# A first pass of a graph kernel with four groups of edges an iteration instead of five

## The diff under test

An iteration takes four groups: two dense, as before, and two gathered. Gathered rows come in units of two chunks over four slots instead of units of four over three slots. There are 101 iterations instead of 81, and each turns one tile of x into its part of `x_part` instead of two. The places of the gathered windows and the groups' first nodes move from spare columns of `meta` to tiles of their own, so VectorE reads its window registers from two rows, 18 values instead of 19. The buffers for splitting x into parts are three instead of four.

```diff
-GROUPS0 = 5
+GROUPS0 = 4
 DENSE = 2
 SPARSE = GROUPS0 - DENSE
...
-UNIT = 4
+UNIT = 2
...
-SLOTS0 = 3
-XBUF = 4
+SLOTS0 = 4
+XBUF = 3
...
-    XPAD = NPAD
+    XPAD = max(NPAD, NB0 * P)
...
+        base_all = carve0((NB0 + 1) * GROUPS0).rearrange("p (b k) -> p b k", k=GROUPS0)
+        win_s = carve0((NB0 + 1) * SPARSE)[0:1, :].bitcast(I32).rearrange("p (b k) -> p b k", k=SPARSE)
...
-                        sp.wait_ge(s_tt, c * HALVES + (h + 1))
-                        sp.dma_start(x_tile, x_pad[bass.ds((b + TILE2 * h) * P, P), :]).then_inc(s_tile, 16)
+                    sp.wait_ge(s_tt, c + 1)
+                    sp.dma_start(x_tile, x_pad[bass.ds(b * P, P), :]).then_inc(s_tile, 16)
...
-                            if j % 5 == 0 and j // 5 < UH:
-                                gathered_sums(c, UH * ph + j // 5)
-                            if j == 2:
-                                turn_x(c, ph)
-                            if j == 8:
-                                x_product(c, ph)
+                            if j % (STEPS // UH) == 0:
+                                gathered_sums(c, UH * ph + j // (STEPS // UH))
+                            if ph == 0 and j == 2:
+                                turn_x(c)
+                            if ph == 0 and j == 8:
+                                x_product(c)
...
-            def load_windows(at):
-                _, values = nc.values_load_multi_w_load_instructions(
-                    meta[0:1, 1, bass.ds(at + DCH, NWIN)].bitcast(I32), engines=[mybir.EngineType.DVE],
-                    min_val=0, max_val=NPAD, skip_runtime_bounds_check_because="windows are kept within 0 and NPAD")
+            def load_windows(b):
+                why = "windows are kept within 0 and NPAD"
+                values = []
+                for row in (win_d[0:1, bass.ds(b, 1), :], win_s[0:1, bass.ds(b, 1), :]):
+                    values += nc.values_load_multi_w_load_instructions(
+                        row.rearrange("p a k -> p (a k)"), engines=[mybir.EngineType.DVE],
+                        min_val=0, max_val=NPAD, skip_runtime_bounds_check_because=why)[1]
                 return values
```

More of the change, by code:

```diff
@@ L86, in graph_kernel @@
     HALF = NT // HALVES
-    XPAD = NPAD
+    XPAD = max(NPAD, NB0 * P)
     assert NT % HALVES == 0 and HALF * SPAN <= 512 and DCH * SPAN + SPARSE * WIN <= 2 * P
-    assert NG0 - NG <= min(SPARSE, AHEAD) and NG0 + DENSE <= META_G
+    assert max(AHEAD, DENSE) <= GROUPS0
     assert all(g % GROUPS0 >= DENSE for g in range(FULL, NG))
-    assert NB0 <= NT <= 2 * NB0 and GROUPS0 <= CHUNKS0 - DCH - DCH - SPARSE
+    assert NT <= NB0 and NG0 == NG and 2 * DCH <= CHUNKS0
     x_pad = nc.dram_tensor("x_pad", (XPAD, C), F32, kind="Internal").ap()
@@ L283, in graph_kernel @@
         win_d = by_block[0:1, :, DCH:2 * DCH].bitcast(I32)
-        win_s = by_block[0:1, :, 2 * DCH:2 * DCH + SPARSE].bitcast(I32)
         NWIN = DCH + SPARSE
-        base_all = by_block[:, :, CHUNKS0 - GROUPS0:CHUNKS0]
-        assert 2 * DCH + SPARSE <= CHUNKS0 - GROUPS0
         raw_dst = acc[:, 0:CH * BATCH].bitcast(I32).rearrange("g (c e) -> g c e", c=CH)
@@ L428, in graph_kernel @@
         UH = UNITS0 // HALVES
-        TILE2 = NT - NB0
         assert HALVES * UH * UNIT <= SLOTS * UNITS and UH == SLOTS0 and UNITS % UNIT == 0
@@ L647, in inverse_deviations @@
                     nc.gpsimd.tensor_tensor(rstd[:, b % STATS, :], rstd[:, b % STATS, :], minus_half[:, 0:BT], ALU.pow).then_inc(s_rstd, 1)
-            pool.wait_ge(s_tst, end0 * (16 * HALVES) + 16)
+            pool.wait_ge(s_tst, end0 * 16 + 16)
             pool.wait_ge(p0.done, 1)
@@ L716, in _, with turn_x, x_product @@
             zero16 = zeros[:, :].bitcast(BF16)
-            def turn_x(c, h):
-                pe.wait_ge(s_tile, c * (16 * HALVES) + 16 * (h + 1))
-                pe.wait_ge(s_to, c * HALVES + (h + 1))
+            def turn_x(c):
+                pe.wait_ge(s_tile, (c + 1) * 16)
+                pe.wait_ge(s_to, c + 1)
                 pe.sem_inc(s_gate)
                 nc.tensor.transpose(psum[:, 5, 0:P], x_tile, ident[:, :]).then_inc(s_tt, 1)
-            def x_product(c, h):
-                pe.wait_ge(s_tc, c * HALVES + (h + 1))
+            def x_product(c):
+                pe.wait_ge(s_tc, c + 1)
                 nc.tensor.matmul(psum[:, 5, P:P + C], xt_tile, wd_t[:, :], start=True, stop=False)
@@ L838, in table_products @@
                 last.then_inc(s_ab, 1)
-            pe.wait_ge(s_to, end0 * HALVES + 1)
+            pe.wait_ge(s_to, end0 + 1)
             pe.sem_inc(s_gate)
@@ L1005, in _ @@
                         copy_counts(c * (HALVES * STEPS) + (RING + STEPS + ph * STEPS + j + 1), (ph + 1) % HALVES, j)
-                        if j == 3:
-                            act.wait_ge(s_tt, c * HALVES + (ph + 2))
+                        if ph == 0 and j == 3:
+                            act.wait_ge(s_tt, c + 2)
                             nc.scalar.activation(xt_tile, psum[:, 5, 0:P], ACT.Copy).then_inc(s_tc, 1)
-                        if j == 9:
-                            act.wait_ge(s_tu, c * HALVES + (ph + 1))
-                            act.wait_ge(s_tst, c * (16 * HALVES) + 16 * (ph + 1))
+                        if ph == 0 and j == 9:
+                            act.wait_ge(s_tu, c + 1)
+                            act.wait_ge(s_tst, (c + 1) * 16)
                             nc.scalar.activation(u_tile, psum[:, 5, P:P + C], ACT.Copy).then_inc(s_to, 1)
-                            act.wait_ge(s_to, c * HALVES + (ph + 2))
-                            act.dma_start(x_part[bass.ds((b + TILE2 * ph) * P, P), :], u_tile).then_inc(s_tst, 16)
-                        if ph == HALVES - 1 and j == 12:
+                            act.wait_ge(s_to, c + 2)
+                            act.dma_start(x_part[bass.ds(b * P, P), :], u_tile).then_inc(s_tst, 16)
+                        if ph == HALVES - 1 and j == 14:
                             act.wait_ge(p0.used, c * UNITS0 + 2 * UNITS0)
@@ L1164, in _ @@
             chunk_base = by_block[:, 0:NB0, 0:DCH]
-            nc.vector.memset(by_block[0:1, 0:1, DCH:DCH + NWIN].bitcast(I32), 0)
+            nc.vector.memset(by_block[0:1, 0:1, DCH:2 * DCH].bitcast(I32), 0)
             nc.vector.memset(dst_ext[:, NG * UNITS:META_G * UNITS], -float(NEVER // 4))
@@ L1168, in _ @@
             nc.vector.memset(sums0_sb, 0.0)
-            nc.vector.memset(by_block[:, 0:1, CHUNKS0 - GROUPS0:CHUNKS0], 0.0)
             chain(nc.vector.tensor_scalar(win_d[:, 1:NB0 + 1, :], chunk_base[0:1, :, :], float(NPAD), None, ALU.min))
@@ L1179, in _ @@
             dve.wait_ge(s_pp, 2)
-            nc.vector.memset(base_f[:, NG:NG0], float(NEVER))
             chain(nc.vector.tensor_scalar(base_f[:, 0:NG], psum[:, 6, 0:NG], float(NPAD), None, ALU.min))
@@ L1183, in _ @@
             base_by_block = base_f.rearrange("p (b k) -> p b k", k=GROUPS0)
-            nc.vector.tensor_copy(base_all[:, 1:NB0 + 1, :], base_by_block)
-            nc.vector.tensor_scalar(win_s[:, 1:NB0 + 1, :], base_by_block[0:1, :, DENSE:GROUPS0], float(NPAD), None, ALU.min)
             nc.vector.tensor_reduce(span1[0:1, 1:2], psum[0:1, 7, P:2 * P], AX, ALU.max)
@@ L1246, in _ @@
             nc.vector.memset(ones16, 1.0)
+            nc.vector.memset(base_all[:, 0, :], 0.0)
+            nc.vector.memset(win_s[:, 0, :], 0)
+            nc.vector.tensor_copy(base_all[:, 1:NB0 + 1, :], base_by_block)
+            chain(nc.vector.tensor_scalar(win_s[:, 1:NB0 + 1, :], base_by_block[0:1, :, DENSE:GROUPS0], float(NPAD), None, ALU.min))
             CHAIN0 = 6
@@ L1266, in make_nodes @@
             def make_nodes(at, value):
-                base = meta[0:WIN, 1, bass.ds(at + (CHUNKS0 - GROUPS0), GROUPS0)]
+                base = base_all[0:WIN, bass.ds(at, 1), :].rearrange("w a k -> w (a k)")
                 linked(nc.vector.tensor_scalar(node_i, base, lane[0:WIN, :], None, ALU.add), value)
@@ L1334, in _ @@
                     made0 = c * CHAIN0
-                    w = load_windows(b * CHUNKS0)
-                    make_nodes(b * CHUNKS0, made0 + 4)
+                    w = load_windows(b)
+                    make_nodes(b, made0 + 4)
                     for ph in range(HALVES):
@@ L1340, in _ @@
                         for j in range(STEPS):
-                            if j % 5 == 0 and j // 5 < UH:
-                                make_onehot0(c, b, UH * ph + j // 5)
+                            if j % (STEPS // UH) == 0:
+                                make_onehot0(c, b, UH * ph + j // (STEPS // UH))
                             if (ph * STEPS + j) % 5 == 1 and (ph * STEPS + j) // 5 < GROUPS0:
@@ L1357, in _ @@
                 nc.vector.tensor_copy(base_all[:, 0, :], base_all[:, NB0, :])
-                nc.vector.tensor_copy(by_block[0:1, 0, DCH:DCH + NWIN].bitcast(I32),
-                                      by_block[0:1, NB0, DCH:DCH + NWIN].bitcast(I32)).then_inc(s_win0, 1)
```

(4 more changed lines are left out.)

## The computation

```python
# L0, layer one: N = 12500 nodes, 412500 edges sorted by dst, 128 channels
x1 = x @ W1.T + b1
x2 = x @ W2.T
deg = segment_sum(ones, dst)[:, None]
agg = segment_sum(x2[src], dst)             # sum of the neighbours' rows
x = layernorm(x + (x1 - x2) * deg + agg)
# L1, layer two: an edge MLP gives weights, then a normalised convolution
h = gelu(concat(x[row], x[col]) @ mlp_w1 + mlp_b1)
ew = sigmoid(h @ mlp_w2 + mlp_b2)
...
x = layernorm(x + segment_sum(xt[row] * norm, col) + conv_b)
```

## The kernel as it stood

| what | value |
|---|---|
| median of 3 runs | 8486.6 us |
| profiled execution, time and span | 8485.29 us, 8483.5 us |
| TensorE matmul busy | 6187.0 us (73%) |
| VectorE busy | 4596.3 us (54%) |
| GpSimd busy | 6307.2 us (74%) |
| first pass gathers (L632) | 1944 |
| L632 in the chain that ended last | 6% of the span |

### Profiler output for the unedited kernel

One profiled execution on the slowest core, in us unless ns is written; L12 is line 12 of the kernel. 1 busy time (PEld: TensorE's weight loads), 2 busy tenths in 40 slices (PEclk: granted clock), 3 DMA queues, 4 the chain that ended last, 5 costly groups with the idle time before them and its releaser, 6 DMA issues.

```text
span 8483.5 us, 215056 instructions
## 1 busy us (share of the span) xinstructions
PE 6187.0 (73%) x64860; PEld 5347.6 (63%) x64860; DVE 4596.3 (54%) x19938; ACT 2554.9 (30%) x6005; POOL 6307.2 (74%) x6512
## 2 busy tenths in 40 slices
PE   4999998898896666666666666666666667777776
PEld 4888887787886555555555555555555556666665
DVE  7777777777777333333333333333333377777777
ACT  3444444444444222222222222222222211111112
POOL 6777777777774777777777777777777777777775
PEclk7999999999998555555555555555555589999999
DMA  3222222222226444444444444444444466666664
GB/s 114 61 61 61 60 60 60 61 61 60 61 60 146 113 114 113 113 112 113 114 113 113 112 113 114 112 113 113 113 114 112 109 174 178 177 178 178 177 178 137
DMA packets 903948, 942.65 MB, mean 111 GB/s; under 512 B 301996, under 2 KB 744230, under 8 KB 903658
## 3 DMA queue, kind: packets, MB, share of 16 engines
q0 software_dynamic: 261520, 544.21, 23.2%
q1 hardware_dynamic: 353577, 254.51, 10.7%
q10 hardware_dynamic: 288818, 143.56, 6.0%
HBM read 769.12 MB, written 175.69 MB: 111 GB/s over the span
## 4 chain that ended last, share of the span: by engine, by line
POOL 51%; issue 28%; PE 11%; DVE 6%; DMA 2%; DVEq 2%; ACT 1%; POOLq 0%; SPq 0%; ACTq 0%
POOL arena L620 44%; POOL arena L632 6%; PE psum L798 4%; PE psum L748 3%; PE psum L734 2%; DVE arena L1300 1%; DVEq L1312 1%; DMA arena<-in_x_dram,idx 1%; PE psum L758 1%; DVE arena L1299 1%; DVE acc L1322 1%; ACT y_all L1029 0%; ACT arena L994 0%; PE psum L726 0%; DVE acc L1136 0%
## 5 line engine op out<-in xcount | busy, mean ns | idle before, releaser
L620 POOL DMA_INDIRECT arena<-table,idx x4444 | 4264.2, 960 | 1382.2 <-issue 1353.4
L632 POOL DMA_INDIRECT arena<-in_x_dram,idx x1944 | 1884.3, 969 | 620.6 <-issue 593.2
L862 PE MATMUL psum<-ident,arena 128*40 128x128 f32 x3248 | 760.6, 414 | 1177.5 <-DVE arena L1226 1177.5
L1491 DVE TENSOR_TENSOR arena<-psum,arena 128x512 f32<-128x512 f32 x404 | 279.4, 692 | 2246.8 <-DMA arena<-table,idx 2239.7
L994 ACT ACTIVATE arena<-psum 128x294 bf16<-128x294 f32 x2608 | 1087.0, 417 | 1312.9 <-PE psum L734 1177.0
L870 PE MATMUL psum<-arena 40*128 40x64 f32 x6464 | 1399.7, 407 | 0.4
L798 PE MATMUL psum<-arena,y_all 128*128 128x96 bf16 x15876 | 1391.8, 211 | 0.0
L870 PEld LDWEIGHTS psum<-arena 40*128 40x128 f32 x6464 | 1344.8, 316 | 44.5 <-ACT arena L1062 14.2
L862 PEld LDWEIGHTS psum<-ident,arena 128*40 128x40 f32 x3248 | 436.4, 144 | 1378.8 <-issue 1225.6
L798 PE MATMUL psum<-arena 128*128 128x96 bf16 x7938 | 1267.3, 211 | 0.0
L798 PEld LDWEIGHTS psum<-arena,y_all 128*128 128x128 bf16 x15876 | 1162.3, 101 | 38.3
(11 more groups left out here) (223 smaller groups left out, 7343.4 us busy)
## 6 DMA issues: line engine op xcount, KB each, us to landing
edge_rows<-arena ACTq DMA_DIRECT2D x404, 320.0 KB, 2.9
arena<-edge_rows SPq DMA_DIRECT2D x404, 320.0 KB
arena<-table,idx POOLq DMA_INDIRECT x4444
arena<-src_lo SPq DMA_DIRECT2D x406, 160.0 KB
arena<-in_x_dram,idx POOLq DMA_INDIRECT x1944
arena<-x_pad SPq DMA_DIRECT2D x162, 64.0 KB
x_part<-arena ACTq DMA_DIRECT2D x162, 64.0 KB
table<-arena SPq DMA_DIRECT2D x14, 672.0 KB, 4.9
```

The costliest lines, as they stand in the source:

```text
L620: pool.indirect_dma_start(out=place[:, s, u, :], out_offset=None, in_=table, in_offset=bass.IndirectOffsetOnAxis(idx[:, s, u:u + 1], 0)).t ...
L632: pool.indirect_dma_start(out=rows0[:, k % SLOTS0, u, :], out_offset=None, in_=x, in_offset=bass.IndirectOffsetOnAxis(idx0[:, q:q + 1], 0) ...
L862: last = nc.tensor.transpose(oh_psum(at % 2)[:, u * P:(u + 1) * P], onehot[:, at, u, :], ident[:, :])
```

## Expected

VectorE and TensorE alternating were to bound the first pass: 15.0 + 2.7 + 6.5 + 0.5 = 24.7 us, 101 periods 2,495 us, 15 more than before. Splitting x and semaphore waits may add 5 to 10: 8,508 us, range 8,420 to 8,610.

## On the chip

The edit cost 2.8% of the run time.

The changed kernel takes 8728.92 us (median of 3 runs, 8721.17 to 8732.59) against 8486.6: 1.0281 times as long, 95% interval 1.0258 to 1.0305. The profiled execution has a span of 8730.7 us.

What follows compares the result with a forecast made beforehand.

Steps and rivals of the forecast that it cites:

- a period of 24.7 us: First pass, each iteration: VectorE and TensorE alternating take 24.7 us, 101 times 2,495 us, 15 more than before.
- the other side: First pass: period falls to 23.8 us, 101 periods take 2,404 us, kernel 8,410 us; faster had a chance of 0.36.
- GpSimd's gathers set the pace: First pass before the change: 24 gathers of 1.27 us fill an iteration of 30.6 us, 81 iterations 2,480 us.
- GpSimd's slack after the change: First pass after the change: 16 gathers an iteration, so GpSimd would allow 20.4 us, below the forecast period.
- The first half: 15.0 us of VectorE, nearly without a wait: Iteration start to end of step 15: VectorE is the slower engine, 15.5 us before, about 0.5 less after.
- the counting ring: Second half of an iteration: a ring of four lets VectorE run only four counting steps ahead of TensorE.
- TensorE at full pace throughout: Second half of an iteration: a TensorE counting step at full pace takes 0.46 us, twelve take 5.5 us.
- The second half: 2.7, 6.5 and 0.5 us: After step 15: keys and one-hots until step 16 2.7, TensorE's twelve steps, chunks and count 6.5, VectorE's last masks 0.5.
- The better overlap that was named for the other side: First pass: TensorE hides its catching up behind VectorE's window reads, period 23.8 us, kernel 8,410; faster had 0.36.
- The run that was feared twice: Whole first pass: a chunk that becomes dense spans over six nodes, running the pass twice; a few chances in a hundred.

## Review

### Why the prediction missed

**Main cause.** The change takes gathers away from an iteration, and the rest of the iteration was nearly as long as the gathers. With a quarter of the gathers taken out of the kernel before, its period fell only from 30.74 to 29.92 us, and to 28.8 in those iterations in which TensorE kept its full clock. Four groups an iteration brought the period down to 27.20 us, 3.54 less, but the part that does not shrink, 32 counting steps, 294 products and VectorE's start of an iteration, is now paid 101 times instead of 81. That is 81 x 3.54 = 287 us saved and 20 x 27.20 = 544 us added, 257 us in the pass; the kernel took 242 us more, 8728.92 against 8486.6. A part of it is TensorE's clock, told below; with the clock held up by extra products the changed kernel still took 158 us more than the kernel before.

**Direction and size.** The forecast was 8,508 us, with slower the likeliest side, from a period of 24.7 us. The side was right, though barely chosen: the forecast lay 21 us above the kernel before, and faster had a chance of 0.36. The size was not, and 8,728.92 lies above the range's end of 8,610. The error is 2.5 us a period, 252 us over 101. The range's low end, 8,420, also left out the 8,410 that the forecast itself gave for the other side.

**"GpSimd's gathers set the pace" of the kernel before.** Only just. They took 1.27 us each, 24 to an iteration, and filled it; but six fewer earned 0.8 us, since VectorE then waited 2.9 us an iteration for group counts. GpSimd's slack after the change was as forecast: it waited for TensorE, 510.6 us in 70 iterations.

**The first half: 15.0 us of VectorE, nearly without a wait.** This step failed, by 1.4 us. It measured 16.4. VectorE's own work was shorter than forecast, 14.4 us where nothing held it. The 2.1 us on top are waits for TensorE to count a group, because the masks of a group have a single buffer; with a second buffer the period fell from 27.20 to 26.00 us. The forecast named the counting ring as the only coupling; the iteration that it read in the kernel before had only 0.18 us of this wait in its first half.

**TensorE at full pace throughout.** This failed too, by 0.9 us. Every TensorE term was taken from rows at full clock. In 54 of 69 iterations of the changed kernel the granted clock fell to 0.50, mostly for some 3.5 us, behind the 1.35 us wait at the iteration's start, just where TensorE had to catch up. Those iterations take 27.2 us and the 15 others 26.2. With 28 products of zeros in that wait the clock stayed at 1.00, the period fell by 0.86 us and the masks' wait from 1.9 to 0.99 us: part of the first half's excess was this. The kernel before has such falls as well, in 32 of 61 iterations, but its gathers set the pace and its period is 30.6 or 30.7 us either way. The change took that slack away.

**The second half: 2.7, 6.5 and 0.5 us.** This failed by 1.1 us. Until step 16 was ready it took 2.6, and TensorE began it 0.15 later. TensorE's steps 16 to 27 then took 7.1 from the first start to the last, and VectorE's end 0.9 after that. One term was misread: a row of 1.06 us with eight products is four chunks, so a chunk is 0.21 us and not 0.13. The trace has two records for each f32 product, 2984 of them beside 1492 gathers of one chunk in 600 to 2500 us of the kernel before:

```profile
L748 PE MATMUL psum<-arena 128*128 128x40 f32 x2984 | 394.4, 282 | 42.6 <-DMA arena<-in_x_dram,idx 28.4 <-issue 4.0
```

A step with a unit of two takes 0.88 us against 0.46 for a bare one. Six chunks of that are 0.5 of the 1.1 us; VectorE's end behind TensorE's last step came 0.4 later than forecast, and most of the rest is TensorE's late start of step 16.

**Checking the sum.** With two mask buffers and the clock held up the halves took 14.4 and 10.9 us and the period was 25.49; the kernel, at 8,558.95 us, was inside the forecast range and still slower than before. So clock and masks together are 1.7 of the 2.5 us missed. What is left is mainly the second half, 1.2 us over its 9.7, less 0.6 us by which VectorE's own work in the first half was forecast too long.

**The better overlap that was named for the other side** did not come: VectorE's window reads were not hidden. Taking them away brought the period to 24.92 us and the kernel to 8,504.82: 2.28 us of the period, more than their own 1.84 us, and the clock stayed up as well. The run that was feared twice, for a chunk of more than six nodes, didn't come either: there are 101 iterations.

**What stays open.** What tips the clock wasn't isolated. With half the gathers left out of the changed kernel it stayed at 1.00 throughout, behind a wait of 1.06 us; the changed kernel itself has iterations of either kind behind the same 1.35 us, and the kernel before behind 1.6 to 1.7 us. Half the gathers left out gave iterations of 25.80 us against 26.2 at the same clock, so those gathers are worth 0.4 us; which of their costs that is wasn't looked into. Units of two against units of four weren't tried alone. TensorE's time for a chunk speaks against a cost there: 0.21 us in a unit of two, and 0.23 in a unit of four by the step from 1506.20 to 1507.58 in the kernel before, less a bare step of 0.46.

### What to carry to other kernels

When a smaller iteration takes work off the busiest engine, ask first how long the iteration is without that engine: leave part of its work out and time it. If the rest is as long, more iterations multiply it. Where two engines alternate, add the serial start, each single buffer between them and the clock at its low level, not only the busy times. Compare iterations at the same clock before a difference is put down to the edit: here the mean of all iterations mixed two kinds that lie 1.0 us apart.

### What the runs showed of the hardware

TensorE's granted clock fell to half behind idle stretches as short as 1.35 us, in 54 of 69 iterations of 27.2 us. Where VectorE and TensorE set the pace a fall cost 1.0 us; where the gathers did, in the kernel before, it cost nothing that shows. 28 more products in the wait kept the clock up in all 72 iterations read, and took 85 us off the kernel.

Reading 18 window registers held VectorE for 1.84 us, and reading 19 for 1.98: about 0.1 us a value.
